# GpSimd waits for its gathers to land, every 27th in the attention and every 18th in the tensor product

**Trace summary.** How to read it: one execution, slowest core, us unless ns; L and a number is a source line. 1 busy time by engine, 2 the same in 40 slices (tenths; PEclk the granted TensorE clock), 3 DMA queues, 4 the chain that set the end, 5 groups by cost and what they waited for, 6 DMA issues and landing times. The chain is left out here.

```text
span 8860.5 us, 66591 instructions
## 1 busy us (share of the span) xinstructions
PE 3716.6 (42%) x20408; PEld 3230.4 (36%) x20408; DVE 5435.8 (61%) x8815; ACT 1914.3 (22%) x2461; POOL 6639.7 (75%) x6677
## 2 busy tenths in 40 slices
PE   1000000000000000000188888888888888888883
PEld 0000000000000000000077777777777777777772
DVE  3244344334434443443388888888888888888883
ACT  0133223323322332332011111111111111111110
POOL 7777777777777777777577777777777777777774
PEclk6555555555555555555599999999999999999996
DMA  7344444444444444444122222222222222222221
GB/s 294 90 111 118 112 111 113 122 108 111 116 118 111 113 121 108 111 114 113 37 61 65 65 66 65 65 65 64 65 65 65 65 65 65 65 65 64 64 65 25
DMA packets 417126, 797.64 MB, mean 90 GB/s; under 512 B 166622, under 2 KB 244174, under 8 KB 404798
## 3 DMA queue, kind: packets, MB, share of 16 engines
q1 hardware_dynamic: 160552, 493.07, 18.5%
q0 software_dynamic: 213216, 166.16, 10.7%
q10 hardware_dynamic: 43062, 134.67, 4.0%
HBM read 499.75 MB, written 293.61 MB: 90 GB/s over the span
## 5 line engine op out<-in xcount | busy, mean ns | idle before, releaser
L985 POOL DMA_INDIRECT feat<-scratch_h,src x3132 | 3270.3, 1044 | 988.3 <-issue 952.8
L539 POOL DMA_INDIRECT kv<-scratch_kv,src_i x3132 | 2965.1, 947 | 959.9 <-issue 959.9
L1011 PE MATMUL psS<-prod,ident 128*128 128x192 f32 x11136 | 2237.7, 364 | 632.8 <-ACT red L1060 632.8
L1011 PEld LDWEIGHTS psS<-prod,ident 128*128 128x128 f32 x11136 | 2138.9, 218 | 722.6 <-ACT red L1060 700.1
L1217 DVE TENSOR_TENSOR prod<-psR,ops 128x384 f32<-128x384 f32 (+1 forms) x3132 | 1918.8, 681 | 604.9 <-PE psR L1001 513.9
L798 PE MATMUL psA<-ident,tail 128*36 128x128 f32 x3 | 0.8, 413 | 3934.1 <-DVEq L823 3934.1
L798 PEld LDWEIGHTS psA<-ident,tail 128*36 128x36 f32 x3 | 0.3, 127 | 3934.3 <-DVEq L823 3934.2
L688 DVE TENSOR_TENSOR qk<-psQ,kv 128x1728 f32<-128x1728 f32 x58 | 113.5, 1958 | 1587.0 <-DMA kv<-scratch_kv,src_i 1587.0
L1000 PE MATMUL psR<-whigh,stack 128*128 128x384 f16 x3132 | 1020.6, 327 | 16.8 <-DVE prod L1217 8.6
L1001 PE MATMUL psR<-wlow,capped 128*128 128x384 f16 x3132 | 1020.6, 327 | 0.0
L1060 ACT ACTIVATE red<-psS,scales 128x192 f32<-128x192 f32 x522 | 219.9, 421 | 2007.0 <-PE psS L1014 1931.4
(11 more groups left out here) (253 smaller groups left out, 4101.5 us busy)
## 6 DMA issues: line engine op xcount, KB each, us to landing
w_row<-in_wT SPq DMA_DIRECT2D x232, 432.0 KB, 7.2
stack<-scratch_hid SPq DMA_DIRECT2D x174, 576.0 KB
scratch_state<-out ACTq DMA_DIRECT2D x58, 1080.0 KB
kv<-scratch_kv,src_i POOLq DMA_INDIRECT x3132
qin<-scratch_qexp SPq DMA_DIRECT2D x58, 864.0 KB
scratch_hid<-high SPq DMA_DIRECT2D x232, 216.0 KB, 3.2
scratch_hid<-low SPq DMA_DIRECT2D x232, 216.0 KB, 3.8
feat<-scratch_h,src POOLq DMA_INDIRECT x3132
```

The costliest lines, as they stand in the source:

```text
L539: nc.gpsimd.indirect_dma_start(kv[b][:, t, :], None, a["kv"], bass.IndirectOffsetOnAxis(ap=src_i[b][:, t:t + 1].bitcast(U32), axis=0)).the ...
L985: nc.gpsimd.indirect_dma_start(feat[h][:, t, :], None, a["h2"], bass.IndirectOffsetOnAxis(ap=src_i[b][:, h * PACK + t:h * PACK + t + 1].bi ...
L1011: nc.tensor.matmul(psS[:, 0:GC].rearrange("p (t c) -> p t c", c=COLS), ident[:, :], prod[r][:, :, j, :], start=(n == 0), stop=False)
```

**Old kernel.**

| | before |
|---|---|
| median of 3 runs | 8865.19 us |
| profiled execution's own time | 8863.05 us |
| its span | 8860.5 us |
| GpSimd (POOL) busy | 6639.7 us, 75% |
| VectorE (DVE) busy | 5435.8 us, 61% |
| TensorE (PE) busy | 3716.6 us, 42% |
| gathers into `kv`, L539 | 3132, 2965.1 us busy, mean 947 ns |
| gathers into `feat`, L985 | 3132, 3270.3 us busy, mean 1044 ns |
| DMA, mean over the span | 90 GB/s |

**Task.**

```python
h = relu(layernorm(x))
q, k, v = h @ Wq, h @ Wk, h @ Wv
scores = einsum('ehd,ehd->eh', q[dst], k[src]) / sqrt(8)          # 4 heads of 8
e = exp(scores - segment_max(scores, dst)[dst])
msg = segment_sum(e[:, :, None] * v[src], dst) / segment_sum(e, dst)
x = x + h + msg @ Wo                                              # attention
h = relu(layernorm(x))
R = relu(edge_weight[:, None] @ w1 + b1) @ w2 + b2                # 64 hidden, 384 weights an edge
Y = spherical_harmonics(edge_attr_3)
m = sum over paths of einsum('euv,ef,evi,ofi->euo', R_path, Y, h[src], C_path)
x = x + segment_sum(m, dst)                                       # tensor product
```

**Modification.** Behind every 27th gather of the attention (twice a chunk), and behind every 18th of the tensor product (once a pack), GpSimd waits until that buffer's semaphore shows all gathers issued so far as landed, and then raises a semaphore that nobody reads (`rests`, `breaths`).

```diff
+REST = 27
+BREATH = 18
...
-        vec_done, zrow_set, chunk_begun = sem("vec_done2"), sem("zrow_set"), sem("chunk_begun")
+        vec_done, zrow_set, chunk_begun, rests = sem("vec_done2"), sem("zrow_set"), sem("chunk_begun"), sem("rests")
...
                             nc.gpsimd.indirect_dma_start(
                                 kv[b][:, t, :], None, a["kv"],
                                 bass.IndirectOffsetOnAxis(ap=src_i[b][:, t:t + 1].bitcast(U32), axis=0)).then_inc(kv_here[b], 16)
+                            if (t + 1) % REST == 0:
+                                pool.wait_ge(kv_here[b], i * (16 * T) + (t + 1) * 16)
+                                pool.sem_inc(rests, 1)
...
-        seeded, vec_done, chunk_begun = sem("seeded"), sem("vec_done4"), sem("chunk_begun4")
+        seeded, vec_done, chunk_begun, breaths = sem("seeded"), sem("vec_done4"), sem("chunk_begun4"), sem("breaths")
...
                                 nc.gpsimd.indirect_dma_start(
                                     feat[h][:, t, :], None, a["h2"],
                                     bass.IndirectOffsetOnAxis(ap=src_i[b][:, h * PACK + t:h * PACK + t + 1].bitcast(U32), axis=0)).then_inc(feat_here[h], 16)
+                                if (t + 1) % BREATH == 0:
+                                    pool.wait_ge(feat_here[h], i * (2 * 16 * PACK) + (b * PACK + t + 1) * 16)
+                                    pool.sem_inc(breaths, 1)
```

**After the run.** The edit cost 8.3% of the run time.

The kernel after takes 9600.18 us, the median of 8 runs (9589.78 to 9606.36), against 8863.79 us for the kernel before in the same session: 736 us more, a ratio of 1.0829 (95% interval 1.0817 to 1.0841). The profiled execution's span is 9602.9 us, 742.4 more than before.

What follows compares the result with a forecast made beforehand. GpSimd's gathers were taken to bound the attention, and the tensor product once its 41 us lead was gone. Rests add 186 and 237 us, together 423 us; predicted 9280 us, range 9170 to 9390.

Steps and rivals of the forecast that it cites:

- the gathers set the pace of the attention, and a rest there is all cost: Attention: GpSimd issues a gather every 1.25 us, none held up by transfers, so waiting for landing removes nothing.
- the way to a faster kernel that the forecast had named: A drained queue shortens issue gaps from 0.30 to 0.20 us; kernel near 8740 us; chance of faster 0.04.
- a rest taken at 1.6 us: Both stages: each rest adds 1.6 us, from landing 1.49 us, renewed issue after it and a few more GpSimd instructions.
- 186 were forecast: Attention: two rests in each of 58 chunks, 116 in all, add 186 us, all on the path.
- its upper bound of 1.9 us a rest: Both stages: the predicted range of 9170 to 9390 us stood for rests costing 1.2 to 1.9 us.
- landing taken as 1.49 us in the tensor product too: Tensor product: the attention's 1.6 us a rest, built on 1.49 us landing, applied to 174 rests, 278 us.
- a lead of 41: Tensor product: VectorE takes up the last set about 41 us after it landed; rests eat this lead first.
- 237 us: Tensor product: 278 us of rests on GpSimd's side, less the 41 us lead, leaves 237 us added.

**Why the prediction named the right side and half the size.**

**Right: the gathers set the pace of the attention, and a rest there is all cost.** With the attention's rests alone the kernel took 9114 us, 255 us more than before, and the gathers themselves stayed at 944 ns in the median. Nor did the gaps between the other gathers shrink, which was the way to a faster kernel that the forecast had named (gaps of 0.20 us): they stayed at 0.30 to 0.32. Nothing had been held up in this stage that a rest could free. The Trainium skill's page "DMA: Bandwidth & Descriptors", section "Anatomy of one DMA — SWDGE (gpsimd) path", puts the fixed part of such a transfer at about 2.0 us, most of it the wait for the write's receipt. The traces agree, a little above it: 0.94 us of gather and 1.5 us until it has landed, 2.4 together in the attention.

**Mis-sized, in both stages: a rest taken at 1.6 us.** That was 1.49 us of landing, less the ordinary 0.30 us gap, plus 0.4 for starting again. Starting again takes 0.9 to 1.2 us there, and 0.98 in the mean of the tensor product: after one rest the data landed at 1020.61 and the next gather began at 1021.84; after another, 7032.25 and 7033.18. A rest of the attention therefore keeps GpSimd idle for 2.45 us, 2.15 more than the ordinary gap; the attention's gathers stretched by 249 us where 186 were forecast. It is not the price of the added instructions: with the 116 waits kept but asking for a gather issued six places earlier, which has landed by then, the kernel took 8859.07 us against 8858.97. So while gathers follow one another, a met wait and a raised semaphore fit into the 0.30 us between two of them; after standing still there are 0.9 us and more. Which part of the way back takes them the runs do not show. (The forecast's own sum gives 9288 us, and 9375 for its upper bound of 1.9 us a rest, where it put 9280 and 9390; next to the miss that is small.)

**Wrong, and the larger part of the miss: landing taken as 1.49 us in the tensor product too.** The forecast carried the attention's landing over, without a reason why it should hold beside this stage's other transfers: 174 rests of 1.6 us, 278 us, less a lead of 41, so 237. The tensor product paid about 481 (736 less the 255 of the attention alone). Its rests keep GpSimd idle for 3.78 us each, because the pack lands only 2.80 us in the mean after its last gather (1.38 to 4.30). In that moment the DMA engines are busy with the loads of TensorE's next operands, 864 KB a pack, issued 2.7 us before that gather ended in the rest shown: 166 GB/s during the rest, against 13 GB/s a few us before these loads. Two runs show that this is the cause. With these loads held back until each rest is over, the landing was 1.47 us in the mean, a rest 2.45, and the whole change cost 507 us and not 736. With the loads left alone and the rest moved from the 18th gather of a pack to the 9th, a rest took 2.37 us and the change cost 482. So the collision is worth 229 to 254 us.

**Luck: 237 us would have been about right without the collision.** Without it the tensor product's part is 507 - 255 = 252 or 482 - 255 = 227 us, on either side of the forecast, but not by the forecast's sum. Its rests cost 174 x 2.15 = 374 us there, 96 more than the 278 that were forecast. With the loads held back, the stage's gathers also took 62 us less (3208.6 against 3270.3), and GpSimd waited 15 us less for source indices (20.2 against 35.5). The forecast had neither term, and together they give back 77 of the 96 us. Why the gathers became shorter no run shows.

**The trace of the kernel before had a sign of it.** Near the start of its tensor product a pack's last gather ended at 4495.61 and the data landed for ScalarE, which had waited 7.46 us for it, only at 4498.87: 3.26 us later and not 1.49. The load of `stack` had been issued 2.6 us before that gather's end.

```profile
4493.02 0.35 SPq L948 DMA_DIRECT2D stack<-scratch_hid  x1
...
4494.66 0.95 POOL L985 DMA_INDIRECT feat<-scratch_h,src  x1 [0.30 <-issue]
...
4498.87 0.32 ACT L1046 ACTIVATE ops<-feat 128x144 f32<-128x144 f32 x1 [7.46 <-DMA feat<-scratch_h,src]
```

**Why each pack meets the loads.** The stage is now paced by its gathers, and VectorE and ScalarE take a pack up the moment it lands. The loads follow from that moment: in two successive packs they were issued 21.7 us after a landing (7004.88 to 7026.59, 7032.25 to 7053.90), and the next landing came 27.4 and 28.0 us after the one before (7032.25, 7060.21). What was chance in the first packs (rests of 2.39, 2.30 and 2.30 us, then 3.28 and 4.50) becomes a fixed phase, with the loads 5.7 and 6.3 us ahead of the landing in these two. These are the rows of after:

```profile
7004.88 0.32 ACT L1054 ACTIVATE ops<-feat 128x144 f32<-128x144 f32 x1 [9.67 <-DMA feat<-scratch_h,src]
...
7053.90 0.34 SPq L953 DMA_DIRECT2D stack<-scratch_hid  x1
...
7060.21 0.32 ACT L1054 ACTIVATE ops<-feat 128x144 f32<-128x144 f32 x1 [7.92 <-DMA feat<-scratch_h,src]
```

In all 170 rests from the fourth on, the loads were issued 2.7 to 4.1 us before the last gather ended. This chain is read from the trace; the two runs bear out its end, not each link.

**Right: the lead is used up first.** The forecast took 41 us off for GpSimd's lead; from the last gather to the end of the kernel it was 222.2 us before and 183.6 after, 38.6 us less.

**The cause in short.** GpSimd, which set the pace of one stage and was only 41 us from setting that of the other, was made to stand still 290 times. At 2.15 us a time beyond the ordinary gap this is 624 us; less 39 us of lead, 62 us of shorter gathers and 15 us of shorter waits for source indices it is 508, against 507 measured with the loads held back (482 with the rest moved to the ninth gather). The loads that ran into the rests of the tensor product cost the remaining 229 to 254 us.

The Trainium skill's page "DMA: Bandwidth & Descriptors", section "Issuing engines are not separate DMA queues", says that transfers started by different engines run on the same 16 DMA engines and interleave. The runs agree: loads issued by the sync engine lengthened the landing of GpSimd's gathers from 1.5 to 2.8 us in the mean, and moving them away brought 1.5 back.

**What to carry to other kernels.**

Before making an engine wait for its own transfers, price the stop in full: the landing, plus the start from standstill, less the ordinary gap, times the number of stops; here 2.15 us each. Where the engine has a lead, first take the lead off. A wait that asks for a transfer some places back still bounds how far the engine runs ahead, and cost nothing here (six places, 8859.07 us against 8858.97). If a full wait must stand, look in the trace for a place where no large load is under way: moving it by nine gathers gave 254 us back here. And price a landing from the stage in which the wait will stand, beside that stage's own loads.

**What the runs showed of the hardware.**

- A 128-row gather has landed, as the engine that waits for it sees it, 1.5 us after the instruction's end in the attention (1.43 to 1.63) and in the tensor product with the loads moved away (1.47 in the mean). With 864 KB of loads issued 2.7 to 4.1 us before that end, it was 2.8 us in the mean and up to 4.3.
- GpSimd took 0.9 to 1.4 us from the landing it waited for to the start of its next gather, though it puts only 0.30 us between two gathers otherwise, also with a met wait and a raised semaphore between them.
- The gathers of the tensor product became slightly cheaper, 1026 ns in the mean against 1044, 57 us in all; no run shows why.
- TensorE's granted clock was 1.00 from 7020 to 7037 us, through the rest, and 0.53 (the lower level, 1.2 GHz) from 7037 to 7042 us, after TensorE had been busy for only 0.63 of the 4.75 us before. Nothing shows that this set the time: VectorE waited for its gathers in all 174 packs, 467.9 us in all.
